# Packing the slots of both expert choices into units of 256 rows, with the weights fetched by row index

## The edit

Routing now counts the filled slots of every expert, both choices one behind the other, and gives each expert as many units of 256 slots as it needs; at most 71 units are possible, and the program always runs 71. For each unit a table `wrow` holds the rows of its expert's weights. GpSimd fetches gate, up and down weights for every unit with indirect transfers into one of two buffers, ScalarE and VectorE split them in twelve slices of 512 columns, between their work on the units before, and the loops over experts are written out as 71 units in a row. The matmuls have 256 columns as before; there are four buffers for gate and up in place of two. Most declarations, and the removed lines of the expert stage, are left out here; the latter are in the listing above.

```diff
-SLOTS = E * 2 * CAP
-TILES = SLOTS // P
-ET = 2 * CAP // P
-KT = E * CAP // P
-CT = 4
-EC = ET // CT
+UNIT = 256
+UNITS = (2 * B * S + E * (UNIT - 1)) // UNIT
+UT = UNIT // P
+TILES = UNITS * UT
+SLOTS = UNITS * UNIT
...
-        zero_r = sb("zero_r", [P, 2 * KT], F32R)
+        zero_r = sb("zero_r", [P, 2 * TILES], F32R)
         lane = sb("lane", [P, P], BF16)
-        tile_no = sb("tile_no", [P, 2, KT], BF16)
+        tile_no = sb("tile_no", [P, TILES], BF16)
...
+                then(v.tensor_tensor(taken[:], whole[:, :, B - 1], offset[:, :, B - 1], ALU.add))
+                then(v.tensor_scalar(taken[:], taken[:], float(CAP), None, ALU.min))
                 then(v.tensor_tensor(offset[:], before_p, offset[:], ALU.add))
+                then(v.tensor_tensor(whole_n[:], taken[:, 0], taken[:, 1], ALU.add))
+                then(v.tensor_scalar(whole_n[:], whole_n[:], float(UNIT - 1), None, ALU.add))
+                then(v.tensor_copy(units_i[:], whole_n[:]))
+                then(v.tensor_scalar(units_i[:], units_i[:], 8, None, ALU.arith_shift_right))
+                then(v.tensor_copy(fill[:], units_i[:]))
+                then(v.tensor_scalar(fill[:, 0:1], fill[:, 0:1], 1.0, None, ALU.max))
+                run = fill
+                for d, dst in ((1, ends), (2, grown), (4, ends)):
+                    then(v.tensor_copy(dst[:, 0:d], run[:, 0:d]))
+                    then(v.tensor_tensor(dst[:, d:], run[:, d:], run[:, 0:E - d], ALU.add))
+                    run = dst
+                then(v.tensor_tensor(first[:], ends[:], fill[:], ALU.subtract))
+                then(v.tensor_scalar(start[:, 0], first[:], float(UNIT), None, ALU.mult))
+                then(v.tensor_tensor(start[:, 1], start[:, 0], taken[:, 0], ALU.add))
+                then(v.tensor_tensor(passed_ends[:], unit_no[:].unsqueeze(2).to_broadcast([P, UNITS, E]),
+                                     ends[:].unsqueeze(1).to_broadcast([P, UNITS, E]), ALU.is_ge))
+                then(v.tensor_reduce(owner[:], passed_ends[:], AXX, ALU.add))
+                then(v.tensor_scalar(owner[:], owner[:], float(E - 1), None, ALU.min))
+                then(v.tensor_scalar(owner[:], owner[:], float(P), part_no[:, 0:1], ALU.mult, ALU.add))
+                then(v.tensor_copy(wrow[:], owner[:]))
...
-                then(v.scalar_tensor_tensor(out=slot[:], in0=eno[:], scalar=2.0 * CAP, in1=place[:],
-                                            op0=ALU.mult, op1=ALU.add))
-                then(v.tensor_scalar(slot[:, 1], slot[:, 1], float(CAP), None, ALU.add))
+                then(v.tensor_tensor(slot[:], eno[:], place[:], ALU.add))
...
-                        v.tensor_scalar(is_tile[:, m % LS], tile_no[:, k], hi[:, k, at], None,
+                        v.tensor_scalar(is_tile[:, m % LS], tile_no[:], hi[:, k, at], None,
...
+    GU_BUFS = 4
+    SLICE = 512
+    SLICES = [(i, k * F + half * SLICE) for half in range(2) for i in range(2) for k in range(KD)]
+    SLICES += [(2, j * SLICE) for j in range(4)]
+    NSL = len(SLICES)
...
+        def slices_at(n):
+            if n == 0:
+                at_f = {f: [(1, 2 * (f - 4)), (1, 2 * (f - 4) + 1)] for f in range(4, FT)}
+                return at_f, [(1, j) for j in range(8, NSL)] + [(2, j) for j in range(4)]
+            at_f = {f: [(n + 1, 4 + f)] for f in range(FT)} if n + 1 < UNITS else {}
+            return at_f, [(n + 2, j) for j in range(4)] if n + 2 < UNITS else []
+        def loaded(n):
+            return 16 * (n // 2 + 1) if n % 2 else 16 * (n // 2)
...
+                def gather_w(n):
+                    if n >= 2:
+                        pool.wait_ge(w_lo_done, (n - 1) * NSL).then_inc(passed, 1)
+                    for i, src in enumerate((wi_gate, wi_up, wo)):
                         nc.gpsimd.indirect_dma_start(
+                            out=raw[:, n % 2, i], out_offset=None, in_=src.rearrange("e p k f -> (e p) (k f)"),
+                            in_offset=bass.IndirectOffsetOnAxis(ap=wrow[:, n:n + 1].bitcast(U32), axis=0),
+                        ).then_inc(w_in[n % 2][i], 16)
+                def gather_x(n):
+                    if n >= 2:
+                        pool.wait_ge(x_turned, n - 1).then_inc(passed, 1)
+                    for t in range(UT):
                         nc.gpsimd.indirect_dma_start(
+                            out=xg[:, n % 2, t], out_offset=None, in_=xrows,
+                            in_offset=bass.IndirectOffsetOnAxis(ap=rowof[:, n * UT + t:n * UT + t + 1].bitcast(U32), axis=0),
+                        ).then_inc(x_in[n % 2], 16)
+                def scatter(n):
+                    pool.wait_ge(y_put, (n + 1) * UT).then_inc(passed, 1)
+                    for t in range(UT):
+                        nc.gpsimd.indirect_dma_start(
+                            out=yrows, in_=ysb[:, n % 2, t], in_offset=None,
+                            out_offset=bass.IndirectOffsetOnAxis(ap=dest[:, n * UT + t:n * UT + t + 1].bitcast(U32), axis=0),
+                        ).then_inc(y_out[n % 2], 16)
+                gather_x(0)
+                gather_w(1)
+                gather_x(1)
+                for n in range(UNITS):
+                    if n:
+                        scatter(n - 1)
+                    if n + 2 < UNITS:
+                        gather_x(n + 2)
+                        gather_w(n + 2)
+                scatter(UNITS - 1)
...
+                def split_hi(n, j):
+                    i, c0 = SLICES[j]
+                    at_least(act, w_in[n % 2][i], loaded(n))
+                    if n >= 2:
+                        act.wait_ge(gu_ready if i < 2 else y_ready, (n - 1) * (FT if i < 2 else UT))
+                    nc.scalar.copy(w_hi[:, n % 2, i, c0:c0 + SLICE], raw[:, n % 2, i, c0:c0 + SLICE]).then_inc(w_hi_done, 1)
...
+                def put(n, t):
+                    act.wait_ge(y_ready, n * UT + t + 1)
+                    at_least(act, y_out[n % 2], (n // 2) * 16 * UT)
+                    nc.scalar.copy(ysb[:, n % 2, t], yp[:, t, 0:D]).then_inc(y_put, 1)
+                def unit(n):
+                    at_f, after = slices_at(n)
+                    for f in range(FT):
+                        act.wait_ge(gu_ready, n * FT + f + 1)
+                        at_least(act, prod_ready, n * FT + f - 1)
+                        nc.scalar.activation(act_g[:, f % 2], gu[:, f % GU_BUFS, 0], ACT.Silu).then_inc(silu_done, 1)
+                        if f > 0:
+                            round_h(n, f - 1)
+                        for v, j in at_f.get(f, []):
+                            split_hi(v, j)
+                    round_h(n, FT - 1)
+                    if n + 1 < UNITS:
+                        turn(n + 1)
+                    for v, j in after[:len(after) // 2]:
+                        split_hi(v, j)
+                    put(n, 0)
+                    for v, j in after[len(after) // 2:]:
+                        split_hi(v, j)
+                    put(n, 1)
+                for j in range(NSL):
+                    split_hi(0, j)
+                    if j == 3:
+                        turn(0)
+                for n in range(UNITS):
+                    unit(n)
...
+                def split_lo(n, j):
+                    i, c0 = SLICES[j]
+                    split[0] += 1
+                    dve.wait_ge(w_hi_done, split[0])
+                    nc.vector.tensor_tensor(w_lo[:, n % 2, i, c0:c0 + SLICE], raw[:, n % 2, i, c0:c0 + SLICE],
+                                            w_hi[:, n % 2, i, c0:c0 + SLICE].bitcast(F32), ALU.subtract).then_inc(w_lo_done, 1)
...
+                def unit(n):
+                    at_f, after = slices_at(n)
+                    for f in range(FT):
+                        dve.wait_ge(silu_done, n * FT + f + 1)
+                        at_least(dve, h_lo_done, n * FT + f - 1)
+                        nc.vector.tensor_tensor(prod[:, f % 2], act_g[:, f % 2], gu[:, f % GU_BUFS, 1],
+                                                ALU.mult).then_inc(prod_ready, 1)
+                        if f > 0:
+                            rest_h(n, f - 1)
+                        for v, j in at_f.get(f, []):
+                            split_lo(v, j)
+                    rest_h(n, FT - 1)
+                    if n + 1 < UNITS:
+                        turn(n + 1)
+                    for v, j in after:
+                        split_lo(v, j)
+                for j in range(NSL):
+                    split_lo(0, j)
...
+                def unit(n):
+                    pe.wait_ge(x_lo_done, n + 1)
+                    for f in range(FT):
+                        if f % 4 == 0:
+                            pe.wait_ge(w_lo_done, n * NSL + f + 4)
+                        at_least(pe, prod_ready, n * FT + f - GU_BUFS + 1)
+                        for a in range(2):
+                            todo = [(k, sw, sx) for k in range(KD) for sw, sx in PAIRS]
+                            for j, (k, sw, sx) in enumerate(todo):
```

(173 more changed lines are left out.)

116 lines of the change are left out of this document (18 added, 98 removed).

## What the kernel has to compute

```python
N = B * S                                            # 8192, D = 256, E = 8, F = 1024
capacity = max(int(N / E * 1.25), 1)                 # 1280
router_probs = softmax(x_flat @ gate_w.T)
top_k_probs, top_k_idx = top_k(router_probs, 2)      # then divided by their sum
for k in range(2):
    eid, ew = top_k_idx[:, k], top_k_probs[:, k]
    pos = cumsum(onehot(eid), axis=0)[eid] - 1       # place in the expert's list
    valid = pos < capacity
    disp = zeros((E, capacity, D)).at[eid, pos].add(where(valid, x_flat, 0))
    gate = silu(einsum('ecd,efd->ecf', disp, wi_gate))
    up = einsum('ecd,efd->ecf', disp, wi_up)
    expert_out = einsum('ecf,edf->ecd', gate * up, wo)
    out += where(valid, ew * expert_out[eid, pos], 0)
```

## Baseline

| what | value |
|---|---|
| median of three executions | 3561.36 us |
| the profiled execution's own time | 3566.18 us |
| its span in the trace | 3564.4 us |
| mean granted TensorE clock over the span | 0.937 |
| TensorE busy (PE) | 3182.7 us, 89% |
| VectorE busy (DVE) | 2183.0 us, 61% |
| ScalarE busy (ACT) | 1872.7 us, 53% |
| GpSimd busy (POOL) | 667.0 us, 19% |

### One profiled run, no edit

How to read it: one execution, slowest core, us unless ns; L and a number is a source line. 1 busy time by engine, 2 the same in 40 slices (tenths; PEclk the granted TensorE clock), 3 DMA queues, 4 the chain that set the end, 5 groups by cost and what they waited for, 6 DMA issues and landing times. The chain is left out here.

```text
span 3564.4 us, 63765 instructions
## 1 busy us (share of the span) xinstructions
PE 3182.7 (89%) x24666; PEld 2184.7 (61%) x24666; DVE 2183.0 (61%) x3329; ACT 1872.7 (53%) x3774; POOL 667.0 (19%) x720
## 2 busy tenths in 40 slices
PE   6866999999999999999996479999999999999980
PEld 4443443443334443443432369999999999999980
DVE  4427888888898888888882863343333333433425
ACT  2321778777777877777775353333333333333320
POOL 0010111111111111111111012323324242424110
PEclk9985999999999999999996669999999999999995
DMA  7752111121111111111101311111111120201009
GB/s 248 230 199 74 45 47 60 61 61 61 49 60 53 44 50 50 61 61 61 57 5 81 156 54 48 48 48 49 48 48 68 30 72 26 83 25 45 28 19 377
DMA packets 91496, 266.27 MB, mean 75 GB/s; under 512 B 20160, under 2 KB 22208, under 8 KB 82624
## 3 DMA queue, kind: packets, MB, share of 16 engines
q1 hardware_dynamic: 72960, 210.83, 17.6%
q0 software_dynamic: 15360, 41.96, 3.7%
q10 hardware_dynamic: 2880, 9.44, 0.7%
HBM read 147.86 MB, written 113.25 MB: 73 GB/s over the span
## 5 line engine op out<-in xcount | busy, mean ns | idle before, releaser
L609 ACT ACTIVATE probs<-scores 128x512 f32<-128x512 f32 (+3 forms) x2560 | 1226.9, 531 | 431.7 <-PE scores L754 383.1
L625 DVE TENSOR_REDUCE maxima<-fill 128x2 f32<-128x1024 f32 x768 | 909.0, 1221 | 112.8 <-PE fill L707 106.6
L754 PE MATMUL scores<-Q,K 50*128 50x512 f32 (+3 forms) x2560 | 603.3, 468 | 72.3 <-ACT probs L609 51.4
L754 PEld LDWEIGHTS scores<-Q,K 50*128 50x128 f32 x2560 | 245.7, 188 | 652.6 <-ACT probs L609 621.9
L770 PE MATMUL acc<-probs,V 128*32 128x512 f32 (+3 forms) x5120 | 612.6, 559 | 0.4 <-POOL probs L570 0.4
L1321 DVE TENSOR_TENSOR X<-X,gu 128x512 f32<-128x512 f32 x320 | 220.1, 688 | 552.0 <-ACT X L1283 552.0
L1283 ACT ACTIVATE X<-gu 128x512 f32<-128x512 f32 x320 | 191.4, 598 | 644.2 <-PE gu L1368 644.2
L1368 PE MATMUL gu<-x_hi,w_hi 128*128 128x256 f32 x2560 | 500.9, 277 | 4.2 <-DVE x_lo L1306 2.1
L1368 PE MATMUL gu<-x_lo,w_hi 128*128 128x256 f32 x2560 | 500.6, 277 | 0.0
L1368 PE MATMUL gu<-x_hi,w_lo 128*128 128x256 f32 x2560 | 500.6, 277 | 0.0
L1368 PEld LDWEIGHTS gu<-x_hi,w_hi 128*128 128x128 f32 x2560 | 387.2, 188 | 4.7 <-issue 4.7
(11 more groups left out here) (175 smaller groups left out, 3340.5 us busy)
## 6 DMA issues: line engine op xcount, KB each, us to landing
qparts<-parts SPq DMA_DIRECT2D x128, 128.0 KB, 2.2
kparts<-parts SPq DMA_DIRECT2D x128, 128.0 KB, 2.3
vstore<-vst SPq DMA_DIRECT2D x16, 1024.0 KB, 4.3
Q<-qparts SPq DMA_DIRECT2D x128, 128.0 KB
K<-kparts SPq DMA_DIRECT2D x128, 128.0 KB
V<-vstore SPq DMA_DIRECT2D x16, 1024.0 KB, 16.3
yrows<-zeros SPq DMA_DIRECT2D x16, 1024.0 KB, 4.2
y_again<-yrows SPq DMA_DIRECT2D x16, 1024.0 KB, 26.9
```

The costliest lines, as they stand in the source:

```text
L609: nc.scalar.activation(probs[:, s % NP, h, c0:CH], scores[:, bank(s * QH + h, par, SB, NS * QH), c0:CH], ACT.Exp, scale=SCALE).then_inc(pr ...
L625: last = nc.vector.tensor_reduce(maxima[:, g, :, hp, t4, part], both, AXX, ALU.max)
L754: last = mm(scores[:, bank(n + a, par, SB, NS * QH), c0:CH], K[r0:r0 + KROWS, par, kt // 4, hp, kt % 4 * P:(kt % 4 + 1) * P], Q[r0:r0 + KR ...
```

## Forecast, written ahead of the run

The prediction took TensorE to bound the expert stage, busy 1347.67 of 1351 us. Its sum was 3561 - 152 + 50 + 12 = 3471, stated as 3475 us, with a range of 3415 to 3590.

## On the chip

Run time went down by 2.9%.

The changed kernel takes 3455.87 us (median of four executions, 3455.64 to 3456.43) against 3563.1 us before (four executions), a ratio of 0.9712 with a 95% interval of 0.9691 to 0.9732: 107 us less. The profiled executions have spans of 3453.9 and 3564.4 us.

A forecast was written before the change was run, and what follows sets the result against it.

The forecast's parts named there:

- the loss per unit: Expert stage: the last h_lo comes late and down matmuls wait 0.6 to 0.8 us a unit, giving back 50 us.
- VectorE's time: Expert stage: a unit asks 15.7 us of VectorE, a gate and up step 1.53 us against TensorE's 1.37; fits barely.
- The count of matmuls: Expert stage: TensorE instructions fall from 11,840 to 10,508, from 1353 to 1201 us, 152 us less.
- The weights: Expert stage: 3 MB per unit, a megabyte of plain load landing in 4.9 us, come just as the first slices want them.
- The loop that might have set the pace: Expert stage, unit to unit: if it takes 20 us rather than 17, the stage is 1420 us and the kernel 3640 us.
- the slower side: Whole kernel ends slower if weights set the pace in the expert stage, kernel 3640 us; chance of slower 0.21.
- Routing: Before the experts: wider routing tables and about twenty more small VectorE steps cost an estimated 12 us.

## Review

### Why the kernel became faster, and why by 107 us

**The main cause is the matmuls that are no longer done.** The expert stage is bound by TensorE before and after (busy 1352 of 1357 us, then 1261 of 1264), and the change takes its matmuls from 11,840 to 10,508. With x and h placed alike, a multiple of 512 bytes from the weights, the expert stage from the first transpose to the last down matmul takes 1424.9 us in the kernel before with its two small tables moved ahead of the weights, 1423.5 us in the changed kernel run with 80 units (as many slots as before), and 1263.5 us in the changed kernel with its 71. So 161 us come from the nine units, and packing, fetching the weights for each unit and splitting them for each unit cost TensorE nothing that can be seen.

The profiled executions are 110 us apart. The expert stage is 93 us of that: 161 less 68, since the matmuls became slower (below). Routing is 7 us longer, the start of the experts 8 us and the combination 4.5 us shorter. The other 12 us lie in attention and what precedes it, where nothing was changed, and are scatter between executions.

**The step that missed is the loss per unit.** The prediction gave back 50 us because the last h_lo (the part of the hidden values that rounding leaves over, which VectorE subtracts) of each unit would come late and hold up the down matmuls by 0.6 to 0.8 us. The matmuls and their loads, added up, waited 2.3 us for h_lo in the whole stage. What was given back in its place has another cause: every matmul became slower, from 114 to 120 ns on average, at a granted clock of 1.00 in both. That is 68 us on the 11,840 matmuls of the kernel before, or 59 us on the 10,508 that are left, which is the figure to hold against the 50; in the forecast every matmul kept 114 ns, so the slower pace stood at nothing. The change dropped two tiles of 160 bytes between the weights and x, and x and h came to lie a multiple of 512 bytes from the weights. This is shown in both directions. The kernel before with only those two tiles moved ahead of the weights went from 3551.3 to 3629.15 us, its expert stage from 1357 to 1425 us; the changed kernel with only an unused 320-byte tile put back there went from 3455.9 to 3409.93 us, its expert stage from 1263.5 to 1214.4 us. Moving all operands together by 32 bytes left the kernel before where it was (3558.01 us against 3561.25). That the forecast of 3475 us lay near the 3455.87 measured is therefore partly luck: 50 us for a wait that was not there stood for 59 us of a slower pace that was not foreseen.

**Why the wait was not there.** VectorE's time was added up from the durations of single instructions: 15.7 us for a unit against TensorE's 16.9 us, and 1.53 us for a step of gate and up against 1.37. Each duration was right (421, 419 and 691 ns), but the stage shows 1010/71 = 14.2 us of busy time for a unit. Instructions in a row overlap: the timeline of the changed kernel has two subtractions of 691 ns in 1.29 us.

```profile
2500.60 1.29 DVE L1316 TENSOR_TENSOR w_lo<-X,w_hi 128x512 fp32r<-128x512 f32 x2 [0.17 <-ACT w_hi L1265]
```

In gate and up a product (L1333), a subtraction of h (L1325) and a weight slice (L1316), 1.53 us by their durations, come every 1.44 us, which is TensorE's own pace for twelve matmuls at 120 ns:

```profile
2508.50 0.42 DVE L1333 TENSOR_TENSOR X<-X,gu 128x256 f32<-128x256 f32 x1
2508.84 0.42 DVE L1325 TENSOR_TENSOR h_lo<-X,h_hi 128x256 fp32r<-128x256 f32 x1
2509.32 0.69 DVE L1316 TENSOR_TENSOR w_lo<-X,w_hi 128x512 fp32r<-128x512 f32 x1
2509.94 0.42 DVE L1333 TENSOR_TENSOR X<-X,gu 128x256 f32<-128x256 f32 x1
```

The slower TensorE gave VectorE more room, but the wait is not there without it either: with the 320 bytes put back, where twelve matmuls take 1.36 to 1.41 us, the loads waited for h_lo five times in 1100 us, 2.6 us in all.

**The count of matmuls** held: the forecast was 152 us for the 1332 that fall away, at 114 ns for each; the 161 us measured are the same matmuls at 120 ns.

**The weights** came just as the first slices wanted them, as the prediction had it: they land in 5.8 to 9.5 us, and ScalarE waits for them about 2 us in nearly every unit, 143 us in all. The loop that might have set the pace, from one scatter over gathers, landing, slices and the last result copy to the next scatter, stayed inside the 17.8 us (1263.5/71) that a unit of TensorE takes, so the slower side did not happen. With the 320 bytes put back the stage takes 1214.4 us, a unit 17.1. In 1100 us of it the waits for the gate weights then grow from 12 to 49 us, the result copies wait for TensorE 4 times in place of 48, as they stand behind slices that wait for weights, and TensorE is idle for 2.9 us. So this loop has little room left there; that it is the next limit was not tested.

**Routing** was taken at 12 us more and measured 7 (the small steps took 37 us in place of 32, the table loop 47 in place of 45). That the experts start 8 us sooner behind it, where the first transposes wait for the gathers of a unit (two) and not of a chunk (four), and that the combination is 4.5 us shorter, was not in the sum.

### What to carry to other kernels

When a stage is bound by TensorE, count its matmuls and then look at what one takes before and after: an even rise of a few per cent over all of them, with no idle time and an unchanged granted clock, is not a matter of waits; here it was the layout. Removing or adding a small tile moves every tile behind it, as the 320 bytes did here, so after such a change compare the distance between the operands that are loaded and those that stream; an unused tile is a cheap test, and here it was worth 49 us of the expert stage. To judge whether a busy engine will fit, use its busy time over a stretch of back-to-back work and not the sum of single durations.

### What the runs showed of the hardware

The spacing of float32r matmuls of 256 columns, each with its own load, depends on how far the loaded and the streamed operand lie apart: 120.0 ns at a multiple of 512 bytes, 116.7 (gate and up) and 118.3 ns (down) at 32 bytes off it, 114 to 115 ns on average at 320 bytes off it, at a granted clock of 1.00 throughout. Moving both together by 32 bytes changes nothing: with the transposes counted in, 114.0 ns on average before and after in the kernel before, and 119.7 ns in the changed kernel. Which accesses meet, with what period in the address, and which distance is best was not tried; three distances were.

The Trainium skill, in the SBUF — State Buffer page (Who interferes with whom), has TensorE read SBUF over two independent ports, one for the operand that streams and one for the loads, and names the port pair that VectorE shares with GpSimd as the only place of contention. By that rule the distance would not matter; here it moved a stage of identical instructions by 68 us, and the measurement decides. The same table says that DMA and compute engines do not contend; with that this case agrees as far as TensorE goes, since its spacing in gate and up was 120.0 ns with 209 GB/s of traffic, and also 120.0 ns with 47 GB/s in the kernel before with the same distance.

At 320 bytes off, the average hides two levels. By the start times each block of matmuls (the gate and up or the down matmuls of one chunk or unit) runs at about 113.4 or at 117.8 ns, and none in between: in the kernel before 69 blocks of 80 at the lower level and 11 at the higher, in the changed kernel with the 320 bytes put back 97 and 45 of 142. The level changed only where the stream was broken, at the transposes between two blocks (6 times in 39, and 36 times in 70) or, in the kernel before, at a gap of over 2 us near 2783 us; the one exception in each is between the last two blocks, which have no transposes between them. What picks the level stays open, and no run looked into it.
